# Scaled PSUM copies of attention sums: ScalarE in place of VectorE, in a two-layer transformer kernel on eight cores

### Which function is being tuned?

```python
def _L0_attn_ref(x, bv_q, bv_k, bv_v):       # 16 heads of 64 features, T = 4096
    x_h = x.reshape(B, T, H, HD)
    Q = x_h * jnp.sign(bv_q)
    K = x_h * jnp.sign(bv_k)
    V = x_h * jnp.sign(bv_v)
    scores = jnp.einsum('bqhd,bkhd->bhqk', Q, K) * SCALE
    attn = jnp.where(causal, jax.nn.sigmoid(scores * 4.0), 0.0)
    return jnp.einsum('bhqk,bkhd->bqhd', attn, V).reshape(B, T, D)
...
x = x + _L0_attn_ref(_layernorm(x, axis=-1), bv_q, bv_k, bv_v)
x = x + _L0_ffn_ref(_layernorm(x, axis=-1), w_gate, w_up, w_down)     # silu(gate) * up, hidden 3072
x = x + _L1_attn_ref(_layernorm(x, axis=-1), W_qkv, b_qkv, ln_w, ln_b)  # band of 256, no softmax
x = x + _L1_ffn_ref(_layernorm(x, axis=-1), packed_weight, weight_scale, bias)  # ternary weights
```

### What was edited?

The 64 "oe" instructions leave VectorE's program and enter ScalarE's at the same items of the order, with the same waits (sums done, transposes of two units earlier done) and the same semaphore at their end. A multiplication by a value per partition becomes an activation with the function Copy and a scale per partition. Nothing else differs.

```diff
--- before.py
+++ after.py
@@ -791,6 +791,15 @@
         kind, b, i = item
         if kind == "qk":
             attend(b, i)
+            continue
+        if kind == "oe":
+
+            m = 8 * b + i
+            a.wait_ge(G.av, P.unit_end[m] + 1)
+            if m > 1:
+                wait_filled(a, G, ("ot", (m - 2) // 8, (m - 2) % 8))
+            a.activation(out=G.of[i % 2][:], in_=G.O[:], func=AF.Copy,
+                         scale=G.con["bvv"][:, i:i + 1]).then_inc(G.oe, 1)
             continue
         if kind == "b3" and b == LAST:
 
@@ -1235,13 +1244,6 @@
                 at = G.at[i % ATS][:, :, 0:128]
                 v.wait_ge(G.sa, i + 1)
                 v.tensor_tensor(out=at, in0=at, in1=G.tri2[:], op=ALU.mult).then_inc(G.mk, 1)
-        elif kind == "oe":
-            m = 8 * b + i
-            v.wait_ge(G.av, P.unit_end[m] + 1)
-            if m > 1:
-                wait_filled(v, G, ("ot", (m - 2) // 8, (m - 2) % 8))
-            v.tensor_scalar(out=G.of[i % 2][:], in0=G.O[:], scalar1=con["bvv"][:, i:i + 1],
-                            scalar2=None, op0=ALU.mult).then_inc(G.oe, 1)
         elif kind == "a1":
             wait_freed(v, G, ("ot", b, 7))
             statistics(item, x[:, i, :])
```

### What did one profiled run look like?

One profiled execution on the slowest core, in us unless ns is written; L12 is line 12 of the kernel. 1 busy time (PEld: TensorE's weight loads), 2 busy tenths in 40 slices (PEclk: granted clock), 3 DMA queues, 4 the chain that ended last, 5 costly groups with the idle time before them and its releaser, 6 DMA issues.

```text
span 2453.2 us, 44823 instructions; the slowest of 8 cores (2437.0 to 2453.2 us)
## 1 busy us (share of the span) xinstructions
PE 2245.9 (92%) x13202; PEld 943.0 (38%) x13202; DVE 1225.5 (50%) x2302; ACT 1240.3 (51%) x1517; POOL 313.6 (13%) x327
## 2 busy tenths in 40 slices
PE   4779889998999999998999999999999999999976
PEld 2433343334443333333333344333333333344443
DVE  5444547533673537535475253652434631348355
ACT  3223235333554356555666656767668777641012
POOL 3110112101110201102010020110110100201022
PEclk9899989999999999999999999999999999999998
DMA  9999877784567743476335763346733356423664
GB/s 182 193 173 189 263 164 164 173 286 160 136 168 206 269 130 116 154 242 201 98 122 164 228 202 104 121 133 208 242 121 112 117 176 187 154 70 128 223 223 163
DMA packets 143633, 421.32 MB, mean 172 GB/s; under 512 B 15600, under 2 KB 27888, under 8 KB 143088
## 3 DMA queue, kind: packets, MB, share of 16 engines
q1 hardware_dynamic: 130272, 364.98, 46.4%
q0 software_dynamic: 13136, 53.48, 13.3%
HBM read 410.01 MB, written 58.72 MB: 191 GB/s over the span
## 4 chain that ended last, share of the span: by engine, by line
PE 75%; DVE 10%; DMA 7%; issue 6%; ACT 2%; POOL 0%; DVEq 0%; SPq 0%; ACTq 0%; POOLq 0%
PE F L901 20%; PE F L927 11%; PE S L862 10%; PE O L878 9%; PE F L911 8%; PE F L972 5%; DMA w<-wgu 3%; PE F L886 2%; PE S L901 2%; DMA wb<-w 2%; ACT at L783 1%; PE F L989 1%; DMA w<-wb 1%; PE F L998 1%; PE F L891 1%
## 5 line engine op out<-in xcount | busy, mean ns | idle before, releaser
L783 ACT ACTIVATE at<-S 128x1024 bf16<-128x1024 f32 (+3 forms) x1152 | 1034.3, 952 | 776.6 <-PE S L862 775.1
L901 PE MATMUL F<-fq,w 128*128 128x512 bf16 x2784 | 662.0, 382 | 24.3 <-DMA w<-wgu 18.0
L901 PEld LDWEIGHTS F<-fq,w 128*128 128x128 bf16 x2784 | 252.8, 98 | 385.0 <-issue 121.0
L927 PE MATMUL F<-w,h 128*128 128x512 bf16 x1440 | 342.0, 380 | 12.0 <-DMA w<-wb 9.0
L862 PE MATMUL S<-qh,kv 64*128 64x512 bf16 (+1 forms) x2240 | 332.4, 370 | 15.8 <-ACT at L783 10.1
L719 POOL TENSOR_TENSOR rs<-ve,half 128x1 f32<-128x1 f32 x160 | 105.3, 659 | 1643.8 <-DVE ve L1110 1636.2
L878 PE MATMUL O<-at,kv 128*64 128x512 bf16 (+1 forms) x2240 | 284.9, 374 | 10.4 <-DVE at L1237 8.2
L1327 DVE SCALAR_TENSOR_TENSOR sg<-F,sg 128x512 f32<-128x512 f32 x175 | 120.8, 690 | 274.9 <-ACT sg L814 273.9
L927 PEld LDWEIGHTS F<-w,h 128*128 128x128 bf16 x1440 | 129.4, 98 | 196.0 <-issue 62.6
L814 ACT ACTIVATE sg<-F 128x512 f32<-128x512 f32 x175 | 105.1, 601 | 159.9 <-PE F L901 152.3
L878 PEld LDWEIGHTS O<-at,kv 128*64 128x64 bf16 x2240 | 105.4, 110 | 179.7 <-issue 123.6
(11 more groups left out here) (175 smaller groups left out, 1800.6 us busy)
## 6 DMA issues: line engine op xcount, KB each, us to landing
w<-wb SPq DMA_DIRECT2D x400, 512.0 KB, 4.5
kv<-kvd SPq DMA_DIRECT2D x280, 256.0 KB, 3.6
w<-wgu POOLq DMA_DIRECT2D x60, 512.0 KB, 9.5
w<-ad SPq DMA_DIRECT2D x36, 512.0 KB, 4.5
XOUT<-x SPq DMA_DIRECT2D x32, 512.0 KB, 5.3
x<-XIN SPq DMA_DIRECT2D x28, 512.0 KB, 7.3
wb<-w SPq DMA_DIRECT2D x28, 512.0 KB, 7.0
wb<-wd POOLq DMA_DIRECT2D x12, 512.0 KB, 42.6
```

Source lines behind the costliest of these rows:

```text
L783: a.activation(out=G.at[g % ATS][:, :, 0:n], in_=G.S[g % 2][:, :, 0:n], func=AF.Sigmoid, scale=0.5).then_inc(G.sa, 1)
L901: mm = t.matmul(G.F[u.bank][:], weights(load)[:, w0 + dc * 128:w0 + dc * 128 + 128], G.fq[:, dc, :], start=dc == 0, stop=dc == 7)
L927: mm = t.matmul(G.F[u.bank][:], G.h[:, h0:h0 + 128], weights(load)[:, j * 512:j * 512 + 512], start=n % 6 == 0 and j == 0, stop=n % 6 == 5 ...
```

### How long did it take before?

| what | before |
|---|---|
| time, median of 3 (lowest, highest) | 2461.2 us (2456.43, 2717.04) |
| profiled execution: time, span of the slowest core | 2454.86 us, 2453.2 us |
| PE busy | 2245.9 us, 92% |
| DVE busy | 1225.5 us, 50% |
| ACT busy | 1240.3 us, 51% |
| POOL busy | 313.6 us, 13% |
| chain that ended last | PE 75%, DVE 10%, DMA 7%, issue 6%, ACT 2% |

### What did the forecast say?

TensorE was taken to bound the kernel; gains of some 2, 1 to 3 and 0 to 3 us, against a 0 to 3 us charge, made about 4 us less than 2455 to 2461 us: 2454 us, range 2444 to 2465.

### Did it help?

Run time stayed within half a per cent, up by 0.27%.

The changed kernel took 2463.64 us (median of 22 runs, lowest 2460.94) against 2457.09 us for the kernel before (22 runs, lowest 2451.01). The ratio is 1.0027, 95% interval 1.0020 to 1.0035: about 6.6 us slower, where 4 us less had been forecast. Repeated twice more beside fresh runs of the kernel before, the change gave 1.0041 (1.0023 to 1.0059) and 1.0035 (1.0019 to 1.0052). Medians are over all executions; the ratios compare only those in which neither die ran at a lower granted clock than the other.

What follows compares the result with a forecast made beforehand.

Steps and rivals of the forecast that it cites:

- TensorE bounds the kernel: Nearly everywhere in the kernel: TensorE is 92% busy and makes up most of the chain of waits.
- the direct waits for the copy limit the gain: TensorE's transposes waited for the copy 14 times, 12.0 us in all, which limits what the copy alone can give back.
- 0.83 us of slack: Last block: sigmoids end at 2165.47, TensorE wants score buffers at 2166.30; the 0.69 us copy fits, evictions may cost 0-3 us.
- The strongest way to the other side: Blocks 4 to 7: copy delays sigmoids, TensorE loses 0.3 us at half of 64 units, about 12 us with evictions; 2470 us.
- Block 0 gains some 2 us: Block 0: copy starts about 0.2 us earlier and takes 0.69 against 0.75 us; about 0.27 us for each of 8 units.
- VectorE, 48 us lighter: Later blocks' waits, where VectorE is late with statistics and normalising, give back 1 to 3 us; its relief another 0 to 3.

Runs made afterwards that it cites:

- the reordered kernel: The change with its copies in blocks 1 to 7 (units 0 to 6) behind the two sigmoids of their visit; 1.0001 and 1.0005 against the kernel before.

### Why was the prediction wrong?

The forecast was 2454 us, about 4 us less than before, and the kernel became 6.6 us slower (2463.64 against 2457.09 us, ratio 1.0027, 1.0020 to 1.0035). The time lies inside the stated range of 2444 to 2465 us, but the direction was wrong.

**The main cause.** ScalarE executes in its program's order, and the copy of the sums O stands there ahead of the two short sigmoids of its visit (0.86 us for both; a visit is the scores of two steps and their two sigmoids). With it they end about 0.3 us later than TensorE wants the score buffers back, where little of another product stands between the scores of two visits: four matmuls (1.04 us) or fewer at 20 of the places, eight at two. The next scores then start 1.54 us after the previous ones in place of 1.24. That happened behind 22 of 55 unit ends in blocks 1 to 7, 6.9 us there and 6.5 us net over all 55 by the start times. Nothing later makes up for it: in blocks 4 to 7 these intervals come to 6.3 us and the blocks as a whole grew by 6.7 and 5.6 us in two pairs of runs. The clock isn't the cause: TensorE's mean granted clock was 0.9718 and 0.9724 for the change in two sessions, against 0.9717 for the kernel before in both. The Trainium skill's Perfetto Trace Analysis (section "Tensor Engine Instruction (MATMUL, LD_WEIGHTS)") says "ACT/DVE/GPSIMD are strict FIFO". The trace agrees for ScalarE: at a unit end in block 6 the change's copy began 0.22 us after the scores, and the sigmoids only 0.81 us after them. With the copy put behind the sigmoids in the program, ScalarE stayed idle until 0.44 us after the scores, ran the sigmoids, and began the copy 1.20 us after the scores, though the sums that it copies were done by the same point as before.

Three runs show it. With only 23 such copies (the 22 and one that cost 0.16 us) on ScalarE the kernel was 5.7 us slower (1.0023, 1.0005 to 1.0042). With only the 33 others of blocks 1 to 7 there it was no slower (0.9989, 0.9976 to 1.0003), though at a granted clock of 0.9728 against 0.9705, which may hide 2 to 3 us. With all 64 on ScalarE, but those of blocks 1 to 7, bar each block's last, behind the two sigmoids, it took 1.0005 (0.9989 to 1.0020) of the time before, where the change itself took 1.0035 in the same session at nearly the same granted clock (0.9727 and 0.9724). So 44 us more ScalarE work in another order cost nothing that the times resolve; its place in the order did.

**"TensorE bounds the kernel, and the direct waits for the copy limit the gain": right.** The waits of TensorE's transposes for the copy fell from 12.0 to 8.5 us.

**"In the last block two sigmoids leave 0.83 us of slack, the copy fits, and I charge 0 to 3 us": the step that failed.** The slack was read at one visit, of the last unit, which is not a visit with a copy and has twelve matmuls (2.76 us) behind its scores. At a visit with a copy the sigmoids are short, but TensorE is back for the buffers after 1.24 us, and that visit's interval was never read. The term was 6.9 us instead of 0 to 3. The program that makes the order allots such matmuls by the width of the scores, and behind a unit's end these are the narrow ones of the next diagonal, so the short visits are just the ones with a copy.

**"The strongest way to the other side is 0.3 us at half of the 64 units, about 12 us": the right mechanism, left outside the range.** It was about 0.3 us at 22 units.

**"Block 0 gains some 2 us, 0.27 us a unit": right in mechanism, too small.** The forecast let the copy start 0.2 us earlier; the traces show 0.43 us. Before, it began 0.21 us after the mask that follows the second sigmoid (50.55 against 50.34); after, it begins 0.22 us ahead of that mask, as the changed kernel's timeline of block 0 shows, with the transposes and the next copy:

```profile
54.01 0.69 ACT L801 ACTIVATE of<-O,c_bvv 128x512 f32<-128x512 f32 x1
54.23 0.29 DVE L1246 TENSOR_TENSOR at<-at,tri 128x256 bf16<-128x256 bf16 x1 [0.41 <-ACT at L783]
...
54.95 0.63 PE L900 MATMUL F<-idf,of 128*128 128x128 f32 x4 [0.45 <-ACT of L801]
...
57.67 0.69 ACT L801 ACTIVATE of<-O,c_bvv 128x512 f32<-128x512 f32 x1
```

The 0.43 us and the 0.06 us by which the copy is shorter make 0.49 us a unit, and a unit now takes 3.66 us (54.01 to 57.67) where it took 4.15. Block 0 ended at 65.2 us instead of 69.2. The 0.49 us holds for five of the seven intervals between its copies, 2.4 us; the last is unchanged. The rest goes with TensorE's clock. In the seven traces with block 0's copies on ScalarE none of the 56 cores was at half the clock before 75 us; in the four with them on VectorE 27 of 32 cores were, most of them for 6.8 us.

**Is that gain kept? At most in part.** With only block 0's copies moved the kernel was 1.5 to 7.9 us faster (0.9981, 0.9968 to 0.9994), but at a granted clock of 0.9722 against 0.9705, worth up to 4.2 us (an estimate), so this run doesn't show it kept. In the profiled executions block 1 ended at 343.8 to 344.3 us with the change and at 342.1 and 346.2 us without, and the reordered kernel, which has the same gain in block 0, was in two sessions level with the kernel before (1.0001 and 1.0005). TensorE waited 18.0 and 28.7 us in all for converted weights in two runs of the kernel before, and 24.5 to 27.1 us in three of the change; that scatter is larger than the gain, and no run took it away. The part that came from the clock is given back: TensorE was at half its clock for 44.4 and 46.1 us of the first 345 us in two runs of the kernel before (mean of eight cores, 5 and 6 us of it in block 0), and for 44.4, 47.4 and 46.9 us in three of the change, all of it later. On the chip of the later runs block 1 ended about 2 to 2.7 us earlier with block 0's copies on ScalarE than the 346.2 us without; on that of the first ones 0.5 to 1.4 us earlier. What of this reaches the end of the kernel stays open.

**"VectorE, 48 us lighter, gives 1 to 3 us in later blocks and 0 to 3 us more": partly seen.** At one place in block 7 a copy on VectorE stood behind a norm's work while the sums of the next unit waited for it, by the timeline of the kernel before:

```profile
1915.76 0.60 PE L862 MATMUL S<-qh,kv 64*128 64x512 bf16 x4
...
1918.01 0.75 DVE L1243 TENSOR_SCALAR of<-O,c_bvv 128x512 f32<-128x512 f32 x1 [0.33 <-issue]
...
1918.91 0.96 PE L878 MATMUL O<-at,kv 128*64 128x512 bf16 x8 [1.58 <-DVE of L1243]
...
1920.41 0.61 PE L862 MATMUL S<-qh,kv 64*128 64x512 bf16 x4
```

and of the changed kernel:

```profile
1924.06 0.67 PE L871 MATMUL S<-qh,kv 64*128 64x512 bf16 x4 [0.26 <-ACT at L783]
...
1927.25 0.60 PE L871 MATMUL S<-qh,kv 64*128 64x512 bf16 x4
```

After the change this wait is gone and the interval is 3.19 us instead of 4.65, which is why block 7 shows 0.5 to 0.9 us of loss where the copies with little behind them cost 2.2. A visit in block 6 became 0.87 us shorter in the same way of comparing. Against this, five visits in blocks 3 to 6 in which TensorE waits for VectorE's masks or normalised tokens became 0.35 to 1.3 us longer, 3.1 us together: the masks stand behind a norm's statistics, which start 0.35 us later after the scores than before. So VectorE's relief brought no gain on the whole.

What stays open beside the above: with all copies but those 23 on ScalarE the kernel was 1.2 to 6.6 us above the one before (1.0016, 1.0005 to 1.0027), which the main cause doesn't explain. The same five visits are 2.9 us longer there; why VectorE reaches them later no run shows. So the 23 copies make the measured loss, but that the other copies cost nothing is not shown: an estimate that takes the granted clock out puts the 33 others of blocks 1 to 7 at some 2.5 us, with a standard error of 1 us.

### What carries over to other kernels?

When an instruction moves to an engine that runs in order, read the slack at the very places where it will stand, for what stands right behind it: here the mean share of ScalarE (51%) and the slack of another visit said that it would fit. An instruction whose result is wanted later (the copy: the next unit's sums, which need O free, began 2.5 us after it, at 1626.78 against 1624.28) belongs behind the one whose result frees a buffer that the bottleneck wants at once (the sigmoids); changing only that took 7.4 us off with all 64 copies still on ScalarE. And where two runs differ by a few microseconds, set their granted clocks beside their times before a gain is ascribed to the edit: here 0.0023 of it was worth up to 5.6 us. A small loss that repeats at fixed places is best found by setting the start times of the same instructions of both kernels side by side.

### What did the runs show of the hardware?

The copy of 128x512 from PSUM to SBUF in f32 with a scale per partition took 0.688 us on ScalarE and 0.750 us on VectorE; a copy of the same shape and types with no operand per partition took 0.607 us on ScalarE, so the operand costs some 0.08 us there. That a hold-up of 0.3 us at the score buffers shows in the list of waits with only 0.24 us was not expected: the intervals between starts are the better measure.

TensorE's granted clock fell to half (1.2 of 2.4 GHz) in stretches of 3.4 to 17 us in the first 345 us. With block 0's copies on VectorE the first such stretch began at 47 to 57 us in 27 of 32 cores; with them on ScalarE, where TensorE was busy for 28.2 in place of 24.7 us of the stretch from 30 to 65 us, none began before 75 us in 56 cores. The time at half clock up to 345 us was nearly the same in both kernels.
